# Two transformer layers on one core: both weightings of a key or query unit in its first step, and side steps spread evenly over the slots of a block

**Trace summary.** The page is one execution under the profiler, slowest core; times in us unless marked ns, Lnnn a source line. Parts: engine busy times, 40 slices in busy tenths (PEclk is TensorE's granted clock), DMA queues, the critical chain, the costliest instruction groups (busy, mean ns, idle before and its releaser), DMA issues.

```text
span 1423.9 us, 21713 instructions
## 1 busy us (share of the span) xinstructions
PE 1243.7 (87%) x8430; PEld 463.2 (33%) x8435; DVE 602.5 (42%) x1515; ACT 1088.5 (76%) x1023; POOL 149.7 (11%) x175
## 2 busy tenths in 40 slices
PE   5799999999999996989987578899999999998885
PEld 3322222222222222988654222222222222222422
DVE  6545444335435422521344566624324322332457
ACT  2499999999999994446321178899999999999362
POOL 2230000000000420247220000000000000000120
PEclk8799999999999997999988679999999999999998
DMA  2112502121120322122000100000000000000001
GB/s 68 44 46 68 175 31 89 60 60 60 60 78 14 113 79 68 49 70 61 16 17 1 36 0 1 1 1 1 1 1 1 1 1 1 1 1 1 1 1 30
DMA packets 62739, 50.15 MB, mean 35 GB/s; under 512 B 14237, under 2 KB 60024, under 8 KB 62632
## 3 DMA queue, kind: packets, MB, share of 16 engines
q1 hardware_dynamic: 60584, 44.50, 10.3%
q0 software_dynamic: 2048, 4.20, 1.0%
HBM read 39.41 MB, written 9.27 MB: 34 GB/s over the span
## 4 chain that ended last, share of the span: by engine, by line
PE 57%; ACT 15%; issue 13%; DVE 12%; POOL 1%; DMA 1%; SPq 0%; DVEq 0%; POOLq 0%; ACTq 0%
PE ps L1414 20%; ACT sb_pr L1065 14%; PE ps L1394 12%; PE ps L1553 3%; PE ps L1562 3%; PE ps L1308 2%; PE ps L1586 2%; PE ps L1572 2%; DVE sb_pr L2095 2%; DVE sb_yb L1831 2%; DVE ps L2102 1%; PE ps L1692 1%; PE ps L1316 1%; DVE sb_hib L1811 1%; PE ps L1302 1%
## 5 line engine op out<-in xcount | busy, mean ns | idle before, releaser
L1065 ACT ACTIVATE sb_pr<-ps 128x1536 f32<-128x1536 f32 (+1 forms) x684 | 934.1, 1502 | 58.1 <-PE ps L1394 52.5
L1414 PE MATMUL ps<-sb_pr,sb_vh 128*9 128x512 f32 x3072 | 408.2, 604 | 1.5 <-DVE sb_pr L2095 1.3
L1394 PE MATMUL ps<-sb_qst,sb_kst 32*128 32x512 f32 (+3 forms) x1664 | 274.6, 478 | 37.2 <-ACT sb_pr L1065 27.5
L1394 PEld LDWEIGHTS ps<-sb_qst,sb_kst 32*128 32x128 f32 x1664 | 109.5, 185 | 389.1 <-ACT sb_pr L1065 348.4
L2095 DVE TENSOR_TENSOR sb_pr<-sb_pr,sb_tb 128x1024 f32<-128x1024 f32 (+7 forms) x108 | 111.1, 1063 | 78.9 <-ACT sb_pr L1065 77.5
L1414 PE MATMUL ps<-sb_pr,sb_vlo 128*9 128x512 f32 x1024 | 136.0, 603 | 2.6 <-DVE sb_pr L2095 2.5
L1394 PE MATMUL ps<-sb_qst,sb_kB 32*128 32x512 f32 (+3 forms) x576 | 103.3, 471 | 22.8 <-ACT sb_pr L1065 22.4
L2102 DVE TENSOR_TENSOR ps<-ps,sb_dtri 128x384 f32<-128x384 f32 (+2 forms) x128 | 52.1, 430 | 115.9 <-PE ps L1394 115.9
L1116 ACT ACTIVATE sb_hb<-ps,sb_wring 128x128 f32<-128x128 f32 x184 | 52.5, 368 | 52.6 <-PE ps L1553 52.5
L1394 PEld LDWEIGHTS ps<-sb_qst,sb_kB 32*128 32x128 f32 x576 | 41.2, 187 | 154.6 <-ACT sb_pr L1065 140.0
L2108 DVE COPY sb_ot<-ps 128x512 f32<-128x512 f32 x32 | 22.1, 691 | 154.7 <-PE ps L1414 154.7
(11 more groups left out here) (308 smaller groups left out, 1094.5 us busy)
## 6 DMA issues: line engine op xcount, KB each, us to landing
sb_tb<-relrows SPq DMA_DIRECT2D x32, 768.0 KB
sb_wres<-in_L_ffn_W_dram SPq DMA_DIRECT2D x16, 256.0 KB, 6.0
hs<-sb_zrow SPq DMA_DIRECT2D x1, 2944.0 KB, 15.3
ys<-sb_ysb SPq DMA_DIRECT2D x46, 64.0 KB, 1.5
sb_xn<-hs SPq DMA_DIRECT2D x5, 256.0 KB, 2.8
sb_hsb<-hs SPq DMA_DIRECT2D x5, 256.0 KB, 4.6
sb_x<-in_L_attn_x_dram SPq DMA_DIRECT2D x4, 256.0 KB, 4.2
sb_w<-in_L_ffn_sW_dram SPq DMA_DIRECT2D x4, 256.0 KB, 5.3
```

The lines of the kernel that those rows point to most:

```text
L1065: a_.activation(probs(L, lo, hi), ps[:, b:b + hi - lo, :], ACT.Exp).then_inc(exp_done[L], 1)
L1394: last = mm(ps[:, n % (SL * SLOTS), lo:hi], keys(v, g)[part, P * kb:P * (kb + 1)], qst[part, b % 2, v, lo:hi], start=True, stop=True)
L1414: last = mm(ps[32 * h:32 * h + VM, 6 + b % 2, :], v_[:, kb, GH * g + h, 0:VM], probs(L, GH * t + h, GH * t + h + 1)[:, 0, :], start=(kb == ...
```

**Old kernel.**

| what | before |
|---|---|
| time, median of 3 runs | 1430.3 us (1429.69 to 1434.21) |
| profiled execution: own time, span | 1425.6 us, 1423.9 us |
| TensorE (PE) busy | 1243.7 us, 87% |
| ScalarE (ACT) busy | 1088.5 us, 76% |
| VectorE (DVE) busy | 602.5 us, 42% |
| mean granted TensorE clock | 0.951 |
| exponentials, L1065, 684 of them | 934.1 us busy |
| weightings, L1831, 64 of them | 691 ns each |

**Reference program.**

```python
# layer 0
scores = jnp.einsum('bihd,bjhd->bhij', q, k) / jnp.sqrt(jnp.float32(D_K))
scores = scores + jnp.transpose(bias, (2, 0, 1))[None]
attn = jax.nn.softmax(scores, axis=-1)
# layer 1
latent_kv = (k + v) @ W_down_kv
k_rec = latent_kv @ W_up_k
v_rec = latent_kv @ W_up_v
scores = jnp.einsum('bhqd,bhkd->bhqk', qh, kh) * scale
decay = jnp.exp(-LAMBDA_DECAY * TIME_STEP * jnp.abs(idx[:, None] - idx[None, :]))
scores = scores * decay[None, None, :, :]
attn = jax.nn.softmax(scores, axis=-1)
out = jnp.einsum('bhqk,bhkd->bhqd', attn, vh)
```

**Modification.** In the second layer's units, the first step now makes both weighted versions (the second into a new tile `yb2`) and then signals that the PSUM bank has been read; the second step rounds and splits both versions. The operations and their number are the same. `place`, which serves both layers, now takes every slot of the window whose `busy` cost is under 2 and picks from that list at even distances, where it took the cheapest slots first, the earliest among equals. Two tiles change their place in SBUF to make room.

```diff
     def place(self, b, steps):
         lo, hi = self.window[b]
-        slots = sorted(sorted(range(lo, hi), key=lambda s: (self.busy(s), s))[:len(steps)])
-        assert len(slots) == len(steps)
+
+        free = [s for s in range(lo, hi) if self.busy(s) < 2]
+        assert len(free) >= len(steps)
+        slots = [free[i * len(free) // len(steps)] for i in range(len(steps))]
...
-            def weighted(L, u, v_, c, src):
+            def weighted(L, u, v_, c, src, dst=yb):
...
-            def key_version1(g, c, src):
-
+            def both_weighted(u, c, src, read):
+
+                weighted(1, u, 0, c, src)
+                weighted(1, u, 1, c, src, yb2).then_inc(read[0], 1)
+                dve.wait_ge(*read)
+
+            def keys_split(g, c):
                 cols = slice(CW * c, CW * (c + 1))
-                link(weighted(1, 1, 0, c, src))
-                split(keys(0, g)[:, cols], 1).then_inc(k_ready[1], 1)
-                dve.wait_ge(k_ready[1], 2 * (NC * g + c) + 1)
-
-            def key_version2(g, c, src, read):
-                cols = slice(CW * c, CW * (c + 1))
-                weighted(1, 1, 1, c, src).then_inc(read[0], 1)
-                dve.wait_ge(*read)
-                split(keys(1, g)[:, cols], 1).then_inc(k_ready[1], 1)
-                dve.wait_ge(k_ready[1], 2 * (NC * g + c) + 2)
...
+                for v_, y_ in enumerate((yb, yb2)):
+                    split(keys(v_, g)[:, cols], 1, y_).then_inc(k_ready[1], 1)
+                    dve.wait_ge(k_ready[1], 2 * (NC * g + c) + v_ + 1)
+
+            def queries_split(b):
+                for v_, y_ in enumerate((yb, yb2)):
+                    split(qst[:, b % 2, v_, :], 0, y_).then_inc(q_ready[1], 1)
+                    dve.wait_ge(q_ready[1], 2 * b + v_ + 1)
...
                 if L == 1:
-                    key_version1(g, c, bank(w.bank[step]))
+                    both_weighted(1, c, bank(w.bank[step]), (w.read, w.use[step] + 1))
                     return
...
                 elif step[0] == "k2":
-                    first = ("k",) + step[1:]
-                    key_version2(step[1], step[2], bank(w.bank[first]), (w.read, w.use[first] + 1))
+                    keys_split(step[1], step[2])
```

More of the change, by code:

```diff
@@ L315, in adaln_two_layers @@
         brow = sb("brow", [1, 2, D])
-        bstrow = sb("bstrow", [1, 2, NG * P])
+        with ExitStack() as s0:
+            bstrow = sb("bstrow", [1, 2, NG * P], scope=s0)
+        yb2 = sb("yb2", [P, CW])
+        wqst = sb("wqst", [P, NG * P])
         bst = sb("bst", [P, 2, NG])
@@ L326, in adaln_two_layers @@
         wup1 = sb("wup1", [32, 2, D])
-        wqst = sb("wqst", [P, NG * P])
         wupst = sb("wupst", [32, NG * P])
@@ L1804, in norm_max, with rest, split @@
                     v.tensor_reduce(nmx[:, L, u, c:c + 1], bank(b), AX, ALU.max).then_inc(nrm_read, 1)
[L1806 to L1812, removed]
+            def rest(dst, u, src=yb):
+                return v.scalar_tensor_tensor(dst, hib[:].bitcast(F32), sgn[:, u:u + 1], src[:], ALU.mult, ALU.add)
+            def split(dst, u, src=yb):
+                link(v.tensor_copy(hib[:], src[:]))
+                return rest(dst, u, src)
             def project0(c):
@@ L1825, in project0 @@
                 norm_max(0, c, 4)
-            def weighted(L, u, v_, c, src):
+            def weighted(L, u, v_, c, src, dst=yb):
                 sign = v_ ^ u
                 far = DECAY * (CW * c - S // 2)
-                return v.scalar_tensor_tensor(yb[:], src, float(np.exp(far if sign else -far)), dup[:, sign, :],
+                return v.scalar_tensor_tensor(dst[:], src, float(np.exp(far if sign else -far)), dup[:, sign, :],
                                               ALU.mult, ALU.mult)
-            def key_version1(g, c, src):
-                cols = slice(CW * c, CW * (c + 1))
-                link(weighted(1, 1, 0, c, src))
-                split(keys(0, g)[:, cols], 1).then_inc(k_ready[1], 1)
-                dve.wait_ge(k_ready[1], 2 * (NC * g + c) + 1)
-            def key_version2(g, c, src, read):
-                cols = slice(CW * c, CW * (c + 1))
-                weighted(1, 1, 1, c, src).then_inc(read[0], 1)
-                dve.wait_ge(*read)
-                split(keys(1, g)[:, cols], 1).then_inc(k_ready[1], 1)
-                dve.wait_ge(k_ready[1], 2 * (NC * g + c) + 2)
[L1848 to L1858, removed]
+            def both_weighted(u, c, src, read):
[3 more added lines that the diff above has]
+            def keys_split(g, c):
+                cols = slice(CW * c, CW * (c + 1))
+                for v_, y_ in enumerate((yb, yb2)):
[5 more added lines that the diff above has]
+                    dve.wait_ge(q_ready[1], 2 * b + v_ + 1)
             def layer1_step(j, c):
@@ L1869, in layer1_step @@
                     dve.wait_ge(unit1_psum, c + 2 if c else 1)
-                    key_version1(0, c, bank(6))
-                    key_version2(0, c, bank(6), (unit1_read, c + 2 if c else 1))
+                    both_weighted(1, c, bank(6), (unit1_read, c + 2 if c else 1))
+                    keys_split(0, c)
                     norm_max(1, c, 7, [0])
@@ L1875, in layer1_step @@
                         dve.wait_ge(unit1_psum, 2)
-                        query_version1(0, bank(6))
-                        query_version2(0, bank(6), (unit1_read, 2))
+                        both_weighted(0, 0, bank(6), (unit1_read, 2))
+                        queries_split(0)
                     norm_max(1, c, 7, [1])
@@ L1909, in query_unit @@
                 if L == 1:
-                    query_version1(b, bank(w.bank[step]))
+                    both_weighted(0, b // NG, bank(w.bank[step]), (w.read, w.use[step] + 1))
                     return
@@ L1967, in aux @@
                 elif step[0] == "q2":
-                    first = ("q",) + step[1:]
-                    query_version2(step[1], bank(w.bank[first]), (w.read, w.use[first] + 1))
+                    queries_split(step[1])
                 elif step[0] == "k2":
-                    first = ("k",) + step[1:]
-                    key_version2(step[1], step[2], bank(w.bank[first]), (w.read, w.use[first] + 1))
+                    keys_split(step[1], step[2])
                 elif step[0] == "gate":
```

**Effect.** The kernel needs nearly the same time, 0.3% more.

The changed kernel took 1432.1 us (median of 20 runs, 1427.58 to 1437.85), against 1429.7 us before (median of 20 runs): a ratio of 1.003 (95% interval 1.0016 to 1.0043), slower by 0.3%. The forecast was 1426 us and faster. The profiled execution took 1432.0 us, its span is 1430.3 us, 6.4 us more than before. The medians differ by 2.4 us only, since the profiled execution of the kernel before (1425.6 us) was 4.1 us faster than its median; differences between the two traces are to be read with that in mind.

A forecast was written before the change was run, and what follows sets the result against it. ScalarE's exponentials were taken to set the pace in the steady second attention, TensorE just behind. A gain of 8 us less 4.5 us for displaced products gave net about 4 us: 1426 us, range 1418 to 1435 us.

The forecast's parts named there:

- The step that failed: Queries moved behind value tiles, both layers: each costs ScalarE 0.38 us, about 12 times, 4.5 us given back.
- The gain in the key blocks: Second attention, where keys are made: earlier bank release and spread steps return 8 us of an estimated 15 us ScalarE wait.
- the 7 us that the prediction left there: Key blocks: ScalarE waiting expected to remain, from key products of about 1.1 us each and uneven gaps among few free slots.
- The products displaced behind tiles: Both layers: some 16 queries and some first-layer keys move behind value tiles, about 12 times 0.38, 4.5 us.
- the prediction's strongest rival: Displaced products find TensorE without lead, cost 1.1 us twelve times: 13 us against 8, giving 1435 us; chance of slower 0.20.

**Why the prediction was wrong.**

- **The main cause.** A query unit is the product that makes the queries of the next block of the attention, with VectorE's work on their two weighted versions. A slot is three score products of TensorE and one exponential of ScalarE, here about 1.4 us (blocks 4 and 5 of the kernel before, 42.7 slots, took 60.9 us). In two blocks of the second attention (4 and 8) the even spread put the query unit only two slots ahead of the scores that use it, which made it late. From the start of its product to the last of its two versions such a unit takes 4.95 us. TensorE stood 2.05 and 3.54 us at the next block's first scores, ran at 1.2 GHz for most of the next 7 us (granted clock 0.51 and 0.52), and the four blocks concerned became 13.9 us longer. That is what undid the gain. With the query unit moved three slots ahead in these two blocks and in block 12, where it had not been late, two steps of the layer norm put behind it, and nothing else changed, the kernel took 1420.9 us against 1432.1, and 0.52% less than the kernel before.

- **The step that failed.** The sum charged a moved query with nothing but the delay of its own product, 0.38 us of ScalarE idle time when it stands behind a value tile. That price was about right (0.37 and 0.49 us at the two late queries). What it left out is that a query has a deadline: the next block's first scores. In the trace before, in the same block 4, the unit stood four slots ahead, and this is how it met its user:

```profile
985.06 1.12 PE L1308 MATMUL ps<-sb_hT,sb_wqst 128*128 128x512 f32 x2
...
989.38 0.75 DVE L1808 SCALAR_TENSOR_TENSOR sb_qst<-sb_hib,sb_sgn,sb_yb 128x512 fp32r<-128x512 f32 x1
...
990.19 0.18 PEld L1394 LDWEIGHTS ps<-sb_qst,sb_kst 32*128 32x128 f32 x1 [0.43 <-DVE sb_qst L1808]
```

The product started at 985.06 us, the second version was ready at 990.13, and the first scores that need it started at 990.19, their weight load having waited 0.43 us. There was no slack left, and the answer stood in the trace of the kernel before; the prediction looked only at what the steps take and not at who waits for them.

- **The gain in the key blocks** (0 to 2, where the next heads' keys are made) was the right mechanism and was sized too low. The earlier release of the PSUM bank and the spread were to return 8 us of 15 us of ScalarE's waiting; ScalarE idled 19.9 us in these blocks before (109.45 - 89.52) and 7.0 us after (95.99 - 89.02), and they became 13.5 us shorter. By all of ScalarE's idle time in these blocks, the 7 us that the prediction left there were right and the 15 us too few. Part of the gain it had no term for: TensorE's mean clock there rose from 0.91 to 0.95, and its busy time for the same 629 products fell from 93.92 to 88.32 us; how much of the 13.5 us this makes is not separated. Neither half does it alone: the early release with the old placement took 1425.3 us, the spread with the old units 1436.2 us, with key blocks 5.2 us shorter and the same late queries.

- **The products displaced behind tiles** (query and key products that now stand behind a product with the values), 4.5 us in the sum and the prediction's strongest rival at 13 us, were not what made it slower. That the time came out near the 1435 us of that rival is chance, since the cause was another. The nine blocks of the second attention without keys or late queries grew by 2.1 us together. For the first layer, giving back the old placement changed the median by 0.1 us (1432.0 against 1432.1); in the traces the first attention took 491.0 us with the spread and 488.3 without, but 486.65 in the trace before. How much the spread costs there stays open within that.

- **The clock.** TensorE was at the full level up to the end of the wait and at the lower one within 2 us after it, in both places of each of the three traces with a late query (mean clock 0.95 to 0.97 over the two blocks around it); in the three traces without one, these blocks show 1.00. How long it stays there differs: the same second-layer code took 68.01 us in blocks 8 and 9 in one trace and 66.55 in another, with mean clocks of 0.95 and 0.97. The Trainium skill, in "TensorE: Matmul & The Clock Gate", section "What's actually happening", says that the throttled state is the default and that activity releases it; the trace agrees in its direction, with a granted clock of 0.51 right after a wait of 2.05 us. The prediction had no such term, though the trace before showed 0.91 in the key stretch.

**What to carry to other kernels.**

A step that is moved in a schedule has a cost and a deadline. Before spreading steps evenly, list for each who waits for its result, and how long the whole chain from its start to that result takes; a step whose chain is 5 us must not stand two slots of about 1.4 us ahead of its user, however cheap it is for the engine that issues it. Even spacing ignores order of urgency; putting the urgent step ahead of those that can wait (here two norm steps) was worth 11.2 us net.

**What the runs showed of the hardware.**

A short wait on TensorE cost two to three times its length: against the kernel with the query moved ahead, the two blocks around a wait of 2.05 us took 5.9 us longer (67.37 against 61.51), those around a wait of 3.54 us 6.9 us (68.01 against 61.08). Behind it the clock fell to half: the value products of a tile took 1.90 us instead of 1.05, and TensorE's busy time for the same 441 products of the first pair rose from 56.31 to 59.52 us, with ScalarE idle ahead of each of the next five exponentials. In the first attention of the changed kernel a wait of 1.46 us, for VectorE's band product which stood behind a query's work, was followed by a fall to a granted clock of 0.50 for some 3 us:

```profile
335.48 1.90 PE L1419 MATMUL ps<-sb_pr,sb_vlo 128*9 128x512 f32 x8 [1.46 <-DVE sb_pr L2089]
...
338.15 1.45 ACT L1070 ACTIVATE sb_pr<-ps 128x1536 f32<-128x1536 f32 x1 [1.95 <-PE ps L1399]
```

This wait stands in all three traces with the even spread in the first layer, and in none of the three with the old placement there.

A wait of such a length is not always followed by a fall. In the kernel before, the wait of 1.62 us at the key product at 876.23 us left the granted clock at 1.00 for the 7 us behind it. With the new units and the old placement, a wait of 1.47 us that ended at 846.46 us was followed by 14 us at the lower level, while one of 1.49 us that ended at 888.91 us left the clock at 1.00:

```profile
847.00:861.00 14.00, 14.00 (x60) 2.53 (x58) 9.13 (x15) 8.20 (x6) 0.00 (x0) 0.51 0.00 0
861.00:919.00 58.00, 51.87 (x384) 14.49 (x380) 36.59 (x68) 52.06 (x38) 0.00 (x0) 1.00 0.01 1
```

So short waits of an engine that is otherwise full can't be priced by their own length.
